# From step 8 of the attention on, the context add and the second norm's low half are made by DVE instead of POOL

**Profile.** How to read it: one execution, slowest core, us unless ns; L and a number is a source line. 1 busy time by engine, 2 the same in 40 slices (tenths; PEclk the granted TensorE clock), 3 DMA queues, 4 the chain that set the end, 5 groups by cost and what they waited for, 6 DMA issues and landing times.

```text
span 435.0 us, 9877 instructions
## 1 busy us (share of the span) xinstructions
PE 341.2 (78%) x2363; PEld 229.1 (53%) x2364; DVE 260.7 (60%) x963; ACT 218.6 (50%) x553; POOL 207.8 (48%) x246
## 2 busy tenths in 40 slices
PE   0699899889789852377997898998989889975860
PEld 0466657557556641245664575665656566643530
DVE  4466877867778786457553454454544454443886
ACT  0666786555647532424652455454554555543430
POOL 1553333168768867853550254454544454535000
PEclk9995975655556555669998899999999999999995
DMA  8712131123324544225424877655645456599512
GB/s 290 275 55 62 57 117 58 60 85 112 128 95 132 176 141 127 87 91 192 164 81 82 104 137 143 140 125 129 138 114 133 110 125 137 119 351 330 173 48 97
DMA packets 82058, 57.84 MB, mean 133 GB/s; under 512 B 58858, under 2 KB 75501, under 8 KB 82032
## 3 DMA queue, kind: packets, MB, share of 16 engines
q1 hardware_dynamic: 63600, 39.60, 33.5%
q0 software_dynamic: 6912, 17.84, 12.3%
q10 hardware_dynamic: 11520, 0.09, 2.1%
HBM read 24.58 MB, written 24.53 MB: 113 GB/s over the span
## 4 chain that ended last, share of the span: by engine, by line
PE 34%; DVE 9%; issue 8%; DMA 5%; POOL 4%; ACT 3%; SPq 2%; another core or an unknown queue 1%; ACTq 1%; DVEq 0%; POOLq 0%
PE bank L734 15%; PE bank L749 12%; DVE x_all L1298 4%; DMA ranked<-ctx_all 3%; PE bank L742 2%; POOL slot_rows L1372 2%; PE bank L740 2%; ACT hh L547 2%; SPq L431 1%; DVE hid L1158 1%; DMA ctx_all<-slot_rows 1%; DVE hh L1163 1%; PE bank L741 1%; ACT ctx_all L588 1%; POOL rows_all L1359 1%
## 5 line engine op out<-in xcount | busy, mean ns | idle before, releaser
L1398 POOL DMA_INDIRECT ranked<-ctx_all x80 | 79.6, 995 | 93.0 <-ACT ctx_all L588 68.5
L749 PE MATMUL bank<-w,hT 128*128 (+3 forms) x560 | 82.3, 279 | 14.1 <-ACT ctx_all L588 6.4
L734 PE MATMUL bank<-w,ctx_all 128*128 x480 | 87.5, 320 | 3.6 <-DMA ctx_all<-slot_rows 3.4
L1372 POOL DMA_INDIRECT slot_rows<-rows_all,slot_k x64 | 70.6, 1103 | 31.9 <-PE bank L734 17.7
L749 PEld LDWEIGHTS bank<-w,hT 128*128 128x128 f16 (+1 forms) x560 | 51.0, 99 | 38.8 <-issue 26.3
L542 ACT ACTIVATE silu<-bank 128x176 f32<-128x176 f32 x112 | 35.5, 317 | 65.0 <-PE bank L734 37.7
L734 PEld LDWEIGHTS bank<-w,ctx_all 128*128 128x128 f16 x480 | 43.2, 99 | 23.4 <-issue 5.1
L1286 DVE COPY hT<-bank 128x384 f16<-128x384 f16 x80 | 28.2, 353 | 40.3 <-PE bank L742 31.4
L1158 DVE SCALAR_TENSOR_TENSOR hid<-bank,silu 128x176 f32<-128x176 f32 x112 | 37.6, 335 | 24.6 <-ACT silu L542 22.4
L1162 DVE TENSOR_TENSOR hh<-hid,hh 128x48 f16<-128x48 f32 x112 | 23.4, 209 | 47.0 <-ACT hh L547 30.9
L588 ACT ACTIVATE ctx_all<-bank,ctx_all 128x256 f32<-128x256 f32 x80 | 37.6, 470 | 23.1 <-PE bank L749 16.0
(11 more groups left out here) (140 smaller groups left out, 576.4 us busy)
## 6 DMA issues: line engine op xcount, KB each, us to landing
wst<-w_dram SPq DMA_DIRECT2D x18, 608.0 KB
w<-ranked SPq DMA_DIRECT2D x16, 512.0 KB, 9.3
slot_rows<-pad_rows SPq DMA_DIRECT2D x17, 144.0 KB
x_all<-x_dram SPq DMA_DIRECT2D x4, 512.0 KB
out_dram<-x_all SPq DMA_DIRECT2D x4, 512.0 KB, 2.9
ctx_all<-ctx_dram SPq DMA_DIRECT2D x1, 1536.0 KB, 10.7
ctx_all<-slot_rows SPq DMA_TRANSPOSE x80
ctx_all<-slot_rows ACTq DMA_DIRECT2D x80, 1.0 KB
```

The source lines that it names most:

```text
L734: i = mm(U[j][:, 0:UP1], xt(2 * part + k), w[:, span(wcol + wpart * WH + k * UP1, UP1)], start=k == 0 and (wpart, part) == (0, 0), stop=k ...
L749: i = mm(y[:, 0:T], hT[0:rows, j, k * P:(k + 1) * P], w[0:rows, span(col, T)], start=start and n == 0, stop=stop and n == len(parts) - 1)
L1372: G.indirect_dma_start(scatter_rows, bass.IndirectOffsetOnAxis(ap=slot_k[:, b * TOPK + k:b * TOPK + k + 1], axis=0), rows32[:, b * ROW32:( ...
L1398: G.indirect_dma_start(ranked, bass.IndirectOffsetOnAxis(ap=pair(m)[1], axis=0), y_sb[:, m % YR, :], None, bounds_check=(TOPK + 1) * TOKEN ...
```

**Old kernel.**

- time, median of 3 runs: 436.74 us (436.08 to 437.79)
- profiled execution: 436.81 us, of which span 435.0 us
- mean granted clock of PE: 0.823 of full speed
- busy, share of the span: PE 78%, DVE 60%, ACT 50%, POOL 48%, PE's weight loads 53%
- instructions: PE 2363, DVE 963, ACT 553, POOL 246

**Computes.**

```python
x = x + xattn(layernorm(x), ctx)      # w_t + input2: ctx itself is added, too
x = x + moe(layernorm(x))             # 16 experts, top 4 of them per token, and 2 shared ones
```

**Modification.** DVE gets two functions of its own, `add_context` and `low`, with the same arithmetic on the same tiles. In DVE's step `low` for tile s-5 comes first of all, and `add_context` for tile s-2 comes behind `normalise2`. Both run from step 8 on (`late`); POOL keeps them in steps 0 to 7. So POOL does the context add of tiles 0 to 5 and the low half of tiles 0 to 2, and DVE that of tiles 6 to 15 and of tiles 3 to 15. At the end of step 7 DVE waits until POOL has done its last of each.

```diff
--- before.py
+++ after.py
@@ -928,6 +928,21 @@
                 wait(dve, S["ht_mm"], b - 1)
                 V.scalar_tensor_tensor(hpre[:, j, :], tx[:, j, :], rs[:, 1 - j, 1:2], c("beta"), ALU.mult, ALU.add).then_inc(S["hpre_ready"], 1)
 
+            def add_context(b, u):
+                dve.wait_ge(S["xn_ready"], b + 1)
+                xs = x_all[:, span(b * T, T)]
+                V.tensor_tensor(xs, xs, ctx_all[:, span(b * T, T)], ALU.add).then_inc(S["xc_ready"], 1)
+
+            def low(b, u):
+                dve.wait_ge(S["hi_ready"], b + 1)
+                V.tensor_tensor(rows_all[:, span(b * ROW + T, T)], xn2[:, u % 2, :], rows_all[:, span(b * ROW, T)],
+                                ALU.subtract).then_inc(S["lo_ready"], 1)
+
+            def late(s, v, lag, part):
+
+                if not isinstance(s, int) or s >= FIRST:
+                    tile(s, v, lag, part)
+
             def residual(b, u):
                 dve.wait_ge(S["o_mm"], b + 1)
                 dve.wait_ge(S["xc_ready"], b + 1)
@@ -1107,6 +1122,7 @@
 
             def step(s, v):
 
+                late(s, v, 5, low)
                 tile(s, v, 3, attended)
                 tile(s, v, 3, latent_stats)
                 group(s, v, 10, chosen_diff)
@@ -1142,6 +1158,7 @@
                 group(s, v, 10, destinations)
                 group(s, v, 10, slots_sum)
                 tile(s, v, 4, normalise2)
+                late(s, v, 2, add_context)
                 group(s, v, 9, mask_add)
                 tile(s, v, 5, logits)
                 group(s, v, 10, slots_out)
@@ -1215,6 +1232,9 @@
                 if stage == "A":
                     if n < 3:
                         stats1(n + 1)
+                    if n == FIRST - 1:
+                        dve.wait_ge(S["xc_ready"], FIRST - 2)
+                        dve.wait_ge(S["lo_ready"], FIRST - 5)
                 elif stage == "R":
                     route_max(b0)
                     route_less_max(b0)
@@ -1377,13 +1397,15 @@
 
             def step(s, v):
 
-                tile(s, v, 5, low)
+                if s < FIRST:
+                    tile(s, v, 5, low)
                 tile(s, v, 1, normalised_low)
                 tile(s, v, 11, scatter[0])
                 tile(s, v, 11, scatter[1])
                 if 3 <= s < B + 4:
                     rstd(s)
-                tile(s, v, 2, add_context)
+                if s < FIRST:
+                    tile(s, v, 2, add_context)
                 tile(s, v, 11, scatter[2])
                 tile(s, v, 11, scatter[3])
             for s in range(B + POOL_LAG):
```

**Predicted.** POOL, busy 67 of 85 us, was taken to bound some steps and the end, DVE's loop the other routing steps. Terms -2.5-0.1-1.15-3.75 = -7.5 took 436.8 to 429.3 us, range 424 to 434.5.

**Effect.** Run time went down by 1.3%.

The changed kernel takes 431.66 us (median of 4 runs, 430.96 to 432.85) against 437.26 of the kernel before in the same session (436.08 to 438.09): ratio 0.9865, 95% interval 0.9823 to 0.9906. The profiled execution takes 432.02 us, its span 430.2, against 436.81 and 435.0. Against 437.26 that is 5.6 us less, between the profiled executions 4.8 less; the forecast was 7.5 less, 429.3 us, between 424.0 and 434.5.

The account below looks back on a forecast made before the run.

Parts of the forecast that it names:

- POOL's lateness, -2.5: Loops of steps 8 to 18: without the moved work POOL's rstd is no longer late in steps 11, 12, 16: -2.5 us.
- how POOL runs without the add: POOL's loop worked out from step 18, which has no context add: 7.85 us, DVE's loop longer in all steps but one.
- The swap on DVE, -0.1: Ten loops: DVE's two added instructions +0.66 us a loop, hidden in four; hpre's 0.41 back in all ten: -0.1.
- L906, -1.15: DVE's L906 between 60 and 180 us, no longer held by POOL's low half: half of 2.3 us, -1.15.
- The shared port: DVE's low half meeting POOL's remaining 0.67 us instruction in all six unhidden loops would cost 4.0 us; none was taken.
- The new waits, nothing: DVE's waits for ACT's high half, the context value and POOL at step 7's end: nothing, at worst 0.72 us once.
- The end, -3.75: Steps 19 and 20: earlier rstd -0.84, last low half no longer behind POOL's scatters -2.9: together -3.75 us.
- What follows shifts as a whole: Shared stage and everything after start earlier at unchanged length: no loss, up to 3 us if scatters don't come forward.
- the gain doesn't come through: Rival, 13%: the shared stage waits for scatters or its start-up and some 3 us return: 432.3 us.
- exchange of collisions: Rival, 12%: port as busy as before, hpre still 0.76 us, +0.66 paid in all ten loops: no change, 437.1 us.
- wait at the head of the step: Rival, 5%: ACT's high half comes late and DVE stands in front of its low half, +6.0 us: 443 us.
- More comes off: Rival, 12%: all of L906's 2.3 us, the 2.0 in step 19, and PE partly at a higher clock: 425 us.

Follow-up runs that it names:

- e1: Only the context add moved to DVE from step 8, every low half left on POOL, against the kernel before: 434.71 us, ratio 0.9918.
- e2: Only the low half moved to DVE from step 8, the context add left on POOL, against the kernel before: 436.08 us, ratio 0.9942.
- e11: Against the kernel before: context add on DVE from step 8, between aggr2 and latent_out; low half on DVE for tiles 14 and 15 only: 427.75 us, ratio 0.9796.
- e7: Against the changed kernel, DVE's low half moved from the head of its step to behind latent_moments: 430.53 us, ratio 0.9868 to the kernel before.
- e8: Against e1, DVE also makes the low half from step 8 into an unread spare buffer: 433.98 us, ratio 0.9895 to the kernel before.
- e3: Against the kernel before, nothing moved to DVE; POOL's context add put behind the step's third and fourth scatter: 438.57 us, ratio 0.9966.

**Why the prediction was right, and where it was not.**

The time lies in the range, and the two stretches that the change works in gave -7.40 us against -7.5. The tail's part came by the mechanism that was forecast. That the loops came to -3.46 against -3.75 is partly luck: their terms were off in both directions, as follows, and the other two profiles of the change have -4.84 and -2.78.

**POOL's lateness, -2.5.** Steps 12 and 16 were relieved, step 15 hardly and step 11 not. The excess over the usual 0.16 was 0.64, 0.38, 0.25 and 1.56 in steps 11, 12, 15 and 16, 2.83 together; after, it is 0.63 in step 11 and 0.19 in step 15: -2.0. The step that failed here is "how POOL runs without the add": I worked out the POOL loop for a step with full scatters on both sides. In step 11 the first norm's low half waited 4.53 us for ACT, and two scatters stand between it and veps, so the backlog was not what made POOL late.

**The swap on DVE, -0.1.** Hpre is 0.35 in all ten loops, 4.1 us back, as forecast and as e1 and e2 show apart. What the two new instructions cost follows by difference only: with -4.1, the -2.0 above and L906's full -1.9 (11 times 0.420 less 0.247), the -3.46 leave +4.5 for them, against the 4.0 that six loops of 0.66 were put at. With the same three terms the other two profiles of the change would leave +3.2 and +5.2. What the prediction didn't see is that the two instructions differ: the low half, moved on top of the addition, costs the loops 2.0 us on balance. Alone it takes 1.25 off (e2); it relieves no collision as large as hpre's, and most of the lateness that it does relieve is gone with the addition already.

**L906, -1.15.** Its mean fell by 0.173 in 11 instances, 1.9 us, nearer the upper bound of 2.3; how much of that lay on the path isn't separated. Nor does it hang on the low half alone, to which the term had put it down. In e1, with every low half on POOL, L906 fell to 0.334. The group in e11, where POOL makes the low half in all the loops:

```profile
L906 DVE SCALAR_TENSOR_TENSOR tmv<-tmv 128x1 f32<-128x1 f32 x11 | 2.4, 218 | 0.3
```

And in e7, where POOL makes none from step 8 on:

```profile
L906 DVE SCALAR_TENSOR_TENSOR tmv<-tmv 128x1 f32<-128x1 f32 x11 | 3.3, 299 | 0.3
```

So it matters when POOL's remaining instructions fall, not only how many they are.

**The shared port.** I took no price, against 0.67 in six loops. In the changed kernel DVE's low half took 0.434 us on average, so it hardly met POOL's remaining instruction there. Where such instructions do meet, one of DVE's took 0.87 us at most in e8, and 2.56 in e3, longer than one of POOL's. The Trainium skill ("SBUF — State Buffer", Who interferes with whom) has an instruction of DVE with two SBUF inputs and one of GpSimd that reads SBUF exclude each other for the whole instruction; the 0.87 us agree with that, and the 2.56 go on through several of POOL's. The move of the addition took 5.43 us off the loops in e1, since it ended a collision in place of keeping it. The Trainium skill ("Perfetto Trace Analysis", Optimizing Scalar/DVE Operations) says that moving work between the two might not help; here it helped.

**The new waits, nothing.** DVE stood idle for 1.0 us ahead of the low half over 13 steps, 0.40 of it, for ACT, in the last.

**The end, -3.75.** Measured -3.94. Step 19: from the moments to the normalisation 2.09 us (168.10 to 170.19) in place of 3.12 (170.37 to 173.49), -1.03 against -0.84; veps is held through weights_low, 1.30 us in place of 0.24, as forecast. Step 20: from there to the logits 3.35 in place of 6.26, -2.91 against -2.9.

**What follows shifts as a whole.** This is the other step that failed: it took the -7.40 to about -6. The rest of the way to the -4.8 between the two profiles is the 1.19 us ahead of step 8. The price was named in the rival "the gain doesn't come through", up to 3 us; measured are +1.35, +1.51 and +2.17 in the three profiles of the change. It goes with the short tail: the stage takes 47.25 to 48.06 us in the four profiles with the long tail (before, e1, e3, e8) and 48.82 to 49.84 in the nine with the short one. The scatters did come forward; the loss sits early in the stage, at the silu of the fourth unit. PE and ACT there, in the kernel before:

```profile
188.12 1.49 PE L734 MATMUL bank<-w,xT_all 128*128 128x352 f16 x6
...
192.31 0.24 PE L740 MATMUL bank<-hal,hh 128*128 128x128 f16 x1 [2.70 <-remote]
...
192.40 0.32 ACT L542 ACTIVATE silu<-bank 128x176 f32<-128x176 f32 x1 [2.93 <-remote]
```

And in the changed kernel, with POOL's scatter that waits for the same count of PE:

```profile
182.30 1.34 PE L734 MATMUL bank<-w,xT_all 128*128 128x352 f16 x6
184.64 0.23 PE L740 MATMUL bank<-hal,hh 128*128 128x128 f16 x1 [1.01 <-DVE hh L1180]
...
185.37 1.06 PE L734 MATMUL bank<-w,xT_all 128*128 128x352 f16 x6
...
187.54 0.32 ACT L542 ACTIVATE silu<-bank 128x176 f32<-128x176 f32 x1 [5.04 <-PE bank L734]
...
187.79 0.96 POOL L1392 DMA_INDIRECT slot_rows<-rows_all,slot_k  x1 [1.95 <-PE bank L734]
```

The silu starts 2.8 us behind the recorded end of its matmuls before, and 3.9 after. Counted from the logits of tile 15, it starts at 12.6 to 12.9 us in the four profiles with the long tail and at 14.0 to 14.2 in the nine with the short one. So between the two kernels it moves forward by 2.6 of the tail's 3.94 us. ACT and POOL, which wait for the same count of PE, are released 0.25 us apart in both kernels, so ACT alone is not what is late. In the kernel before PE itself stands still until 192.31, 0.09 us ahead of the silu; in the changed one it goes on and makes the fifth unit's matmuls first (185.37 to 186.43). Whether PE's work or only its signal is late isn't shown, since the ends of matmuls in a profile are modelled. Why it is late was not found, and no run here took it away.

**The rivals.** There was no exchange of collisions (hpre 0.35) and no wait at the head of the step worth the name (1.0 us in all). "More comes off" counted on the granted clock of PE, which did rise from 0.54 to 0.61 of full speed over the stretch, between its levels of 1.2 and 2.4 GHz; what that gave isn't separated. The signs that were named came out, but for rstd in steps 11 and 15 and for the stage behind, which got longer.

**To carry to other kernels.**

Split a move into its instructions and price each against what it relieves: here one of the two paid in the loops (it ended a collision with hpre on the critical path), the other, on top of it, only in the last two steps, where an engine's backlog stood in front of it. Put a moved instruction where the receiving engine already waits: there the ten additions of 0.43 us cost 0.65 us less in all than at the end of the step, in one profile. A gain ahead of a stage need not arrive in full: 1.35 to 2.17 us of this one were lost in the stage behind.

**What was not expected of the hardware.**

- One DVE instruction of two SBUF inputs can be held through several of POOL's: 2.56 us for one that takes 0.21 in the kernel before (e3).
- POOL's veps, one instruction with one input of 128x1, took 1.30 us in place of 0.24 (the same step in the kernel before) beside DVE's weights_low of 1.39 us. So not only scatters are held by it.
- The stretch up to step 8 takes 67.40, 69.66 and 62.59 us in three profiles of one kernel, the change. Up to 7 us between executions of the same code is more than the change gained; so two profiles were compared by stretches cut at the same instructions, and even these differ: the ten loops took 94.00 to 96.06 us in the same three.
